# Large attention with its products interleaved on TensorE, and 64-key causal attention on halves of the array

### Which function is being tuned?

```python
q = (x @ Wq + bq).reshape(1, B * N, H, hd)          # 1, 2048, 16, 16
kv = (cond @ Wkv + bkv).reshape(1, -1, 2, H, hd)
k, v = (kv[:, :, 0], kv[:, :, 1])
...
q = _fq_sym(q, axis=-1)
k = _fq_sym(k, axis=-1)
v = _fq_sym(v, axis=2)
attn = jnp.einsum('bhqd,bhkd->bhqk', q, k)
attn = jax.nn.softmax(attn.astype(jnp.float32), axis=-1)
attn = _fq_unsigned(attn, axis=-1)
out = jnp.einsum('bhqk,bhkd->bhqd', attn, v)
```

```python
H, HD = (16, 128)
q = (h @ wq + bq).reshape(b, s, H, HD).transpose(0, 2, 1, 3)   # b = 32, s = 64
k = (h @ wk + bk).reshape(b, s, H, HD).transpose(0, 2, 1, 3)
v = (h @ wv + bv).reshape(b, s, H, HD).transpose(0, 2, 1, 3)
...
q = q * cos + _rotate_half(q) * sin
k = k * cos + _rotate_half(k) * sin
scores = jnp.einsum('bhqd,bhkd->bhqk', q, k) / math.sqrt(HD)
scores = jnp.where(causal[None, None], scores, jnp.finfo(jnp.float32).min)
probs = jax.nn.softmax(scores.astype(jnp.float32), axis=-1)
out = jnp.einsum('bhqk,bhkd->bhqd', probs, v)
...
return out @ wo + bo
```

### What was edited?

In the large attention TensorE's order within a step becomes one maximum product, one score product, four weighing products, four times over, where it was two maximum products and two score products, twice over, and then all 16 weighing products. The maximum products get a ring of three banks in place of two, and the weighed values one bank in place of two; ScalarE no longer waits for a transposing DMA of its own before it writes, and VectorE's copy of the weighed values moves up behind the first maximum of a step. For the first tile of each head the weighing stays in one piece at the end of the step.

In the causal attention the turned tokens are laid out so that 128 neighbours hold two sequences in an order of its own, and a score product covers one sequence: 64 columns of the array by 64 keys, eight in a step for four before, the two of a pair placed on different halves of the array's columns. Mask, softmax and normalisation cover 64 keys a query in place of 128. Two transposes do for four, and the weighted sums are eight products on halves of the array's rows, which write two banks. The projections keep two banks.

```diff
@@ -733,8 +733,9 @@
-    def __init__(self, kit, src, dst, turns, copies_a, copies_v, affine=None):
-        self.kit, self.src, self.dst, self.affine = kit, src, dst, affine
+    def __init__(self, kit, src, dst, turns, copies_a, copies_v, affine=None, pairs=False):
+        self.kit, self.src, self.dst, self.affine, self.pairs = kit, src, dst, affine, pairs
         self.turns, self.copies_a, self.copies_v = turns, copies_a, copies_v
     def tensor(self, e, arrives):
@@ -744,7 +745,11 @@
                 t = b * TPB + i
                 if c == 0:
                     arrives(e, t)
-                m = e.transpose(self.kit.bank(n)[:, i * P:(i + 1) * P], self.src[:, t, c * P:(c + 1) * P], self.kit.ident)
+                out = self.kit.bank(n)[:, i * P:(i + 1) * P]
+                if self.pairs:
+                    pair = self.kit.bank(n)[:, i // 2 * 2 * P:(i // 2 + 1) * 2 * P]
+                    out = pair.rearrange("p (s i n) -> p i s n", s=2, i=2)[:, i % 2]
+                m = e.transpose(out, self.src[:, t, c * P:(c + 1) * P], self.kit.ident)
             m.then_inc(self.turns, 1)
     def place(self, n):
@@ -1170,6 +1175,7 @@
 N_PREP = 3
 RING = 4
 LATE = 6
+MAX_RING = 3
 def heads(ap):
@@ -1342,47 +1348,53 @@
         self.project_tensor(e)
     def attend_tensor(self, e):
         n_steps = len(self.STEPS)
         for n in range(n_steps + LATE):
             for b in range(NBLK):
                 if n < n_steps:
                     self.max_products(e, n, b)
-                if b % 2 == 1 and 2 <= n <= n_steps + 1:
-                    self.score_products(e, n - 2, b // 2)
-            if n >= LATE:
-                self.weigh(e, n - LATE)
+                if 2 <= n <= n_steps + 1:
+                    self.score_products(e, n - 2, b)
+                if n >= LATE and self.STEPS[n - LATE][1] > 0:
+                    self.weigh(e, n - LATE, b)
+            if n >= LATE and self.STEPS[n - LATE][1] == 0:
+                for quarter in range(4):
+                    self.weigh(e, n - LATE, quarter)
     def max_products(self, e, n, b):
         s, (h, t) = self.s, self.STEPS[n]
         u = NBLK * n + b
         if t == 0 and b == 0:
             e.wait_ge((s.stack0, s.stack1)[h % 2], 6 * DMA * (h // 2 + 1))
-        if u >= 2:
-            e.wait_ge(s.maximum, u - 1)
-        e.matmul(self.kit.bank(u % 2), self.stacks[h % 2][0][0:KR, t * P:(t + 1) * P],
+        if u >= MAX_RING:
+            e.wait_ge(s.maximum, u - MAX_RING + 1)
+        e.matmul(self.kit.bank(u % MAX_RING), self.stacks[h % 2][0][0:KR, t * P:(t + 1) * P],
                  self.stacks[h % 2][1][0:KR, b * BANK:(b + 1) * BANK], start=True, stop=True).then_inc(s.max_mm, 1)
-    def score_products(self, e, n, half):
+    def score_products(self, e, n, b):
         s, (h, t) = self.s, self.STEPS[n]
-        u = 2 * n + half
-        if u >= 2:
+        u = 2 * n + b // 2
+        if u >= 2 and b % 2 == 0:
             e.wait_ge(s.weights, u - 1)
-        for b in range(2):
-            m = e.matmul(self.kit.bank(2 + 2 * (u % 2) + b), self.stacks[h % 2][0][0:KR, t * P:(t + 1) * P],
-                         self.stacks[h % 2][1][0:KR, half * HALF + b * BANK:half * HALF + (b + 1) * BANK],
-                         start=True, stop=True)
-        m.then_inc(s.score_mm, 1)
-    def weigh(self, e, n):
+        m = e.matmul(self.kit.bank(3 + 2 * (u % 2) + b % 2), self.stacks[h % 2][0][0:KR, t * P:(t + 1) * P],
+                     self.stacks[h % 2][1][0:KR, b * BANK:(b + 1) * BANK], start=True, stop=True)
+        if b % 2 == 1:
+            m.then_inc(s.score_mm, 1)
+    def weigh(self, e, n, quarter):
         s, (h, t) = self.s, self.STEPS[n]
-        if t == 0 and h >= 2:
-            e.wait_ge(s.raw, h - 1)
-        e.wait_ge(s.whole, n + 1)
-        for j in range(NT):
-            m = e.matmul(self.kit.bank(6 + h % 2)[:, t * HD:(t + 1) * HD], self.probs_t[n % RING][:, j, :],
+        if quarter == 0:
+            if t == 0 and h >= 1:
+                e.wait_ge(s.raw, h)
+            e.wait_ge(s.whole, n + 1)
+        for j in range(4 * quarter, 4 * quarter + 4):
+            m = e.matmul(self.kit.bank(7)[:, t * HD:(t + 1) * HD], self.probs_t[n % RING][:, j, :],
                          self.v_nat[:, j, h * HD:(h + 1) * HD], start=j == 0, stop=j == NT - 1)
-        m.then_inc(s.weighed, 1)
+        if quarter == 3:
+            m.then_inc(s.weighed, 1)
@@ -1463,15 +1475,15 @@
                     self.maximum(e, n, b)
                 if b == 0 and 1 <= n <= n_steps:
                     self.largest(e, n - 1)
-            if n > LATE and self.STEPS[n - LATE - 1][1] == NT - 1:
-                self.copy_raw(e, self.STEPS[n - LATE - 1][0])
+                if b == 0 and n > LATE and self.STEPS[n - LATE - 1][1] == NT - 1:
+                    self.copy_raw(e, self.STEPS[n - LATE - 1][0])
     def maximum(self, e, n, b):
         s, u = self.s, NBLK * n + b
         e.wait_ge(s.max_mm, u + 1)
         if b == 0 and n >= 4:
             e.wait_ge(s.weights, 2 * (n - 3))
-        e.tensor_reduce(self.mx[:, n % 4, b:b + 1], self.kit.bank(u % 2), AX.X, ALU.max).then_inc(s.maximum, 1)
+        e.tensor_reduce(self.mx[:, n % 4, b:b + 1], self.kit.bank(u % MAX_RING), AX.X, ALU.max).then_inc(s.maximum, 1)
     def largest(self, e, n):
         s, m = self.s, self.mx[:, n % 4]
@@ -1482,7 +1494,7 @@
         s = self.s
         e.wait_ge(s.weighed, NT * (h + 1))
         e.tensor_copy(self.raw[:, :, h * HD:(h + 1) * HD],
-                      self.kit.bank(6 + h % 2)[:, 0:D].rearrange("p (t d) -> p t d", t=NT)).then_inc(s.raw, 1)
+                      self.kit.bank(7)[:, 0:D].rearrange("p (t d) -> p t d", t=NT)).then_inc(s.raw, 1)
@@ -1517,14 +1529,14 @@
         self.project_scalar(e)
     def exponentials(self, e, n, half):
         s, (h, t), u = self.s, self.STEPS[n], 2 * n + half
         if half == 0:
             e.wait_ge(s.bias, n + 1)
-            if n >= RING:
-                e.wait_ge(self.crossed(n), DMA * (n // RING))
         e.wait_ge(s.score_mm, u + 1)
         e.activation(self.probs_i[n % RING][:, half * HALF:(half + 1) * HALF],
-                     self.kit.psum[:, (2 + 2 * (u % 2)) * BANK:(4 + 2 * (u % 2)) * BANK], ACT.Exp,
+                     self.kit.bank(3 + 2 * (u % 2), 2), ACT.Exp,
                      bias=self.mx[:, n % 4, 5:6], scale=self.sq[:, t, h:h + 1],
                      accum_out=self.sums[:, half, t, h:h + 1]).then_inc(s.weights, 1)
@@ -1653,7 +1667,10 @@
         cols = loaded("l3_cols", list(A["w_l3_cols"].shape), A["w_l3_cols"])
         self.bias = (cols[:, 8:24], cols[:, 24:40])
         self.rope = loaded("l3_rope", [P, 2, BANK], A["c_rope"])
-        self.mask = loaded("l3_mask", [P, TPB, P], A["c_causal"])
+        self.mask = sbuf("l3_mask", [P, TPB, S])
+        for i in range(2):
+            own = slice(i * S, (i + 1) * S)
+            self.loads.append((self.mask[own], A["c_causal"][own, :, own]))
         self.bv_row = loaded("l3_bv", [P, H3 * HD3], A["L1_ffn_bv"].partition_broadcast(P))
         self.bo_row = loaded("l3_bo", [P, D], A["L1_ffn_bo"].partition_broadcast(P))
         self.yT = sbuf("l3_yT", [P, DC, N_TOK])
@@ -1663,26 +1680,24 @@
         self.rot = [[sbuf(f"l3_{n}{i}", [P, BANK]) for i in range(2)] for n in "qk"]
         self.swap = [sbuf(f"l3_swapped{i}", [P, BANK]) for i in range(2)]
         self.by_cos = [sbuf(f"l3_by_cos{i}", [P, BANK]) for i in range(2)]
-        self.soft = [sbuf(f"l3_soft{i}", [P, TPB, P]) for i in range(2)]
+        self.soft = [sbuf(f"l3_soft{i}", [P, TPB, S]) for i in range(2)]
         self.small = [sbuf(f"l3_small{i}", [P, 2, TPB]) for i in range(2)]
-        self.pT = [sbuf(f"l3_pT{i}", [P, BANK]) for i in range(2)]
+        self.pT = [sbuf(f"l3_pT{i}", [P, 2, P]) for i in range(2)]
         self.oT = [sbuf(f"l3_oT{i}", [P, BANK]) for i in range(2)]
         self.ln = Norm(kit, kit.x, h3, self.s.steps, self.s.roots)
         self.ln1 = Norm(kit, h3, self.y, self.s.steps1, self.s.roots1)
         self.turned = Turned(kit, self.y, self.yT, self.s.turns, self.s.copies_a, self.s.copies_v,
-                             (cols[:, 0:2], cols[:, 2:4]))
+                             (cols[:, 0:2], cols[:, 2:4]), pairs=True)
         self.STEPS = [(b, h) for b in range(NBLK) for h in range(H3)]
         self.last = last = len(self.STEPS)
-        proj, att = [], []
-        for n in range(-2, last + 3):
-            proj += [("q", n)] if 0 <= n < last else []
-            att += [("turn", n - 2)] if 0 <= n - 2 < last else []
-            att += [("score", n - 1)] if 0 <= n - 1 < last else []
-            proj += [("k", n)] if 0 <= n < last else []
+        proj = []
+        for n in range(-2, last):
+            proj += [("q", n), ("k", n)] if n >= 0 else []
             proj += [("v", n + 2)] if n + 2 < last else []
-            att += [("attend", n - 2)] if 0 <= n - 2 < last else []
         self.proj_place = {what: u for u, what in enumerate(proj)}
```

(65 more changed lines are left out.)

### What does the profiler show before the change?

The page is one execution under the profiler, slowest core; times in us unless marked ns, Lnnn a source line. Parts: engine busy times, 40 slices in busy tenths (PEclk is TensorE's granted clock), DMA queues, the critical chain, the costliest instruction groups (busy, mean ns, idle before and its releaser), DMA issues.

```text
span 3257.5 us, 51668 instructions
## 1 busy us (share of the span) xinstructions
PE 2714.2 (83%) x19391; PEld 1598.4 (49%) x19394; DVE 2085.3 (64%) x4390; ACT 1539.0 (47%) x2916; POOL 1011.9 (31%) x1084
## 2 busy tenths in 40 slices
PE   3999895588888888759999999794799965478999
PEld 1555454244344444335666666553576742234556
DVE  8887316788888888755666666546555559534221
ACT  1545212388888888715666666320233336221110
POOL 4220011477777777702232332201221213000000
PEclk9999898799999999959999999797899987888999
DMA  4432000144444444330000000100322310020000
GB/s 112 76 73 40 30 1 18 26 99 103 101 101 97 103 102 101 82 128 1 1 1 1 1 1 1 38 1 21 63 57 52 62 52 1 1 76 0 7 7 13
DMA packets 376137, 150.38 MB, mean 46 GB/s; under 512 B 282160, under 2 KB 370352, under 8 KB 374896
## 3 DMA queue, kind: packets, MB, share of 16 engines
q1 hardware_dynamic: 375888, 147.09, 20.1%
HBM read 58.16 MB, written 15.47 MB: 23 GB/s over the span
## 4 chain that ended last, share of the span: by engine, by line
PE 59%; DVE 25%; DMA 7%; issue 3%; POOL 3%; SPq 2%; ACT 1%; POOLq 0%; DVEq 0%; ACTq 0%
DVE l_mx L1474 11%; PE psum L969 10%; PE psum L1737 7%; PE psum L985 6%; PE psum L1362 5%; PE psum L298 3%; PE psum L1729 3%; PE psum L1774 3%; PE psum L1371 3%; PE psum L1383 3%; PE psum L279 2%; PE psum L1746 2%; DMA l_max_dram<-l_nmaxt 2%; DVE l_nmax L348 2%; PE psum L1763 2%
## 5 line engine op out<-in xcount | busy, mean ns | idle before, releaser
L1474 DVE TENSOR_REDUCE l_mx<-psum 128x1 f32<-128x512 f32 x1024 | 652.3, 683 | 100.5 <-PE psum L1362 100.0
L1526 ACT ACTIVATE l_probs_i<-psum,l_mx,l_sq 128x1024 uint8<-128x1024 f32 x512 | 616.0, 1203 | 75.1 <-PE psum L1371 61.9
L1627 POOL CAST l_probs_t<-l_probs_x 128x2048 bf16<-128x2048 uint8 x256 | 483.6, 1890 | 79.6 <-DMA l_probs_x<-l_probs_i 66.7
L422 ACT ACTIVATE l_probs<-psum 128x512 f32<-128x512 f32 (+1 forms) x512 | 250.7, 541 | 380.1 <-PE psum L282 215.6
L348 DVE TENSOR_REDUCE l_nmax<-psum 128x2 f32<-128x512 f32 (+1 forms) x512 | 293.5, 612 | 126.4 <-PE psum L265 98.9
L969 PE MATMUL psum<-l_yT,l_up 128*128 128x512 f32 (+2 forms) x640 | 289.1, 599 | 1.7 <-issue 0.9
L1876 ACT ACTIVATE l_swapped<-psum,l_cols 64x512 f32<-64x512 f32 x256 | 174.6, 682 | 227.5 <-PE psum L1737 224.3
L1362 PE MATMUL psum<-l_stack0k,l_stack0q 96*128 96x512 bf16 x512 | 179.9, 392 | 65.5 <-DVE l_mx L1474 34.5
L1817 DVE SCALAR_TENSOR_TENSOR l_by_cos<-psum,l_cols,l_rope 128x512 f32<-128x512 f32 x128 | 96.1, 751 | 196.7 <-ACT l_swapped L1876 191.1
L1362 PE MATMUL psum<-l_stack1k,l_stack1q 96*128 96x512 bf16 x512 | 175.5, 383 | 52.5 <-DVE l_mx L1474 34.8
L1931 POOL TENSOR_TENSOR l_q<-l_by_cos,l_swapped 128x512 f32<-128x512 f32 x64 | 81.4, 1271 | 385.6 <-DVE l_swapped L1819 385.6
(11 more groups left out here) (349 smaller groups left out, 4954.1 us busy)
## 6 DMA issues: line engine op xcount, KB each, us to landing
l_q_stack<-l_parts_dram SPq DMA_DIRECT2D x192, 64.0 KB
l_k_stack<-l_parts_dram SPq DMA_DIRECT2D x192, 64.0 KB
l_probs_x<-l_probs_i SPq DMA_TRANSPOSE x256, 2.7
l_parts_dram<-l_parts0q SPq DMA_DIRECT2D x16, 192.0 KB, 2.0
l_parts_dram<-l_parts0k SPq DMA_DIRECT2D x16, 192.0 KB, 4.6
l_parts_dram<-l_parts1q SPq DMA_DIRECT2D x16, 192.0 KB, 2.0
l_parts_dram<-l_parts1k SPq DMA_DIRECT2D x16, 192.0 KB, 4.6
x_res<-x SPq DMA_DIRECT2D x4, 512.0 KB, 5.7
```

The source lines that it names most:

```text
L422: e.activation(self.probs[m % 6][:, a, :], self.kit.bank(3 + u % 3)[:, 0:2 * w], ACT.Exp).then_inc(s.weights, 1)
L1474: e.tensor_reduce(self.mx[:, n % 4, b:b + 1], self.kit.bank(u % 2), AX.X, ALU.max).then_inc(s.maximum, 1)
L1526: e.activation(self.probs_i[n % RING][:, half * HALF:(half + 1) * HALF], self.kit.psum[:, (2 + 2 * (u % 2)) * BANK:(4 + 2 * (u % 2)) * BAN ...
L1627: e.tensor_copy(self.probs_t[n % RING].rearrange("p (c two) n -> p c two n", two=2), pairs).then_inc(s.whole, 1)
```

### How fast was the old version?

| what | value |
|---|---|
| median time of 3 runs | 3261.41 us |
| profiled execution: its time, span | 3259.3 us, 3257.5 us |
| granted TensorE clock, whole span | 0.932 |
| TensorE, VectorE, ScalarE, GpSimd busy | 83%, 64%, 47%, 31% |
| large attention: first to last start of L1474 | 625.5 to 1364.6 us, 256 steps |
| in it, 820 to 1400 us: TensorE busy, clock | 486.30 us, 0.97 |
| causal attention: first to last start of L1826 | 1486.5 to 2059.0 us, 64 steps |
| near it, 1640 to 2100 us: TensorE busy, clock | 444.88 us, 0.97 |

### Faster or slower?

Slower: a run takes 7.2% more time than it did.

The changed kernel takes 3492.97 us (median of 4 runs, 3488.92 to 3494.47) against 3256.23 us for the kernel before (4 runs, 3249.88 to 3263.70): a ratio of 1.0724 with a 95% interval of 1.0694 to 1.0754. The profiled executions have spans of 3490.8 and 3257.5 us, 233.3 us apart.

A forecast was written before the change was run, and what follows sets the result against it. The prediction took ScalarE to bound the large attention's step and TensorE to be never idle for long in the causal one. Its sum was 3261 - 46 (48 saved, 2 left for the single bank) - 20 = 3195 us, range 3148 to 3232.

The forecast's parts named there:

- The weighing comes earlier, but the widened weights have some us to spare.: Large attention: claimed that weighing earlier in the step is covered by slack in the widened weights; no cost was put on it.
- 2 x 1.35 = 2.70 us, 48 us saved: Large attention: ScalarE's two exponentials, 1.35 us apart, set the step; 0.19 us saved, times 256.
- the 2.47 us that the prediction had computed for it: Large attention: VectorE's four maxima and the small one could go round in about 2.47 us.
- The 84% that TensorE was said to be busy: Large attention: TensorE busy 84% of the stage, 2.42 us a step, so it should keep VectorE and ScalarE fed.
- The 2 us set aside for the single bank of weighed values: Large attention: the single bank costs a little at each of 16 heads; 2 us left for it.
- 20 us were forecast, 0.32 us in each of 64 steps: Causal attention: transposes about 0.22 us and scores 0.1 us shorter a step, weighing unchanged.
- The rival named for a slower kernel: Causal weighing 0.86 us longer (+41 us net), large-attention step 2.95 us (+15 us): 3317 us; chance of slower 0.04.

### Why was the prediction wrong?

The prediction said 3195 us, 3148 to 3232, with 91% for faster. It was 3493 us. The main cause is one wait: with the new order a weighing product in the first head of the large attention stopped TensorE for 1.89 us, up to 649.42 us of the span. Its clock fell from 2.4 to 1.2 GHz in that wait, and it stayed there for the rest of the large attention, so that a step took 3.80 us in place of 2.89. With nothing changed but the six transfers of each head's stacks, spread over six steps so that no transposing DMA has to queue behind all of them, the changed kernel took 3151.4 us: 342 us less, and 3.4% faster than the kernel before, which took 3262.6 us beside it. That is one run, but 342 us is far beyond the spread of 14 us that the kernel before shows over four runs.

Point by point:

- **"The weighing comes earlier, but the widened weights have some us to spare."** This is the step that failed. The slack was read in the steady state. In the first head's third step SyncE's queue gets the six transfers of the next head, 4.5 us of issue, ahead of a transposing DMA. GpSimd, which widens the weights that this DMA turns, then waited 3.72 us for it, and TensorE 1.89 us for GpSimd. The kernel before has that delay too (a wait of 3.07 us on GpSimd), and none of it reaches TensorE. The change took away what had covered it: the weighing moved up by three quarters of a step and steps at full clock fell to 2.4 to 2.5 us. Weighing at the end of the step again, with the short steps, did not cover it either: waits of up to 0.89 us were left, the clock fell at 773 us, and the kernel took 3425.7 us.
- **The clock was taken for granted.** The sum used durations at the clock granted before (1.00 from 900 to 1360 us) and had no term for losing it. A wait of 1.89 us would have cost 2 us by itself; through the clock it cost the stage 338 us (3.80 less 2.48 us, 256 times). At 1.2 GHz a 512-column product starts every 0.43 us in place of 0.215, eight of them and the weighing need 3.84 us a step, and TensorE, which had time to spare, becomes what sets the step. Three waits of TensorE put in far into the stage, some 10 us in all, show that this is cause and effect: they brought the kernel with spread transfers from 3151 to 3366 us, and the kernel before from 3255 to 3416 us, and in both the clock was low from there to the end of the stage.
- **That the stage gains at full clock was right, and its size was taken too small.** The prediction let ScalarE set the step at 2 x 1.35 = 2.70 us, 48 us saved. At full clock the step is 2.48 us, 105 us saved (739.1 less 634.1 us). Its 1.35 us from one exponential to the next were taken for ScalarE's own pace. They were not: in the changed kernel at full clock exponentials start 1.18 us apart (at 639.76, 640.94 and 642.12 us of its timeline). What held them 1.35 us apart in the old order is not shown. VectorE is what sets the step, at the 2.47 us that the prediction had computed for it and set aside, with ScalarE close behind (busy 438.93 and 432.40 of 440 us). The 84% that TensorE was said to be busy in this stage were read up to 1400 us, past its end; from 900 to 1360 us it is 394.70 of 460 us, or 86% and 2.48 us a step. The 2 us set aside for the single bank of weighed values do not show: in the steady part TensorE never waits for more than 0.65 us.
- **The causal attention: no gain in the step that the sum was made of.** 20 us were forecast, 0.32 us in each of 64 steps, and 4.2 us came (572.5 to 568.3 us). But the steady step went the other way, from 9.10 to 9.14 us, which is some 2 us lost. What was won lies at the ends of the stage: the first three of the 63 intervals between maskings are 3.8 us shorter together, and the last two 2.7 us. Part of the first is the clock, which was still partly low there in the kernel before (0.84 over its first 10 us of the stage) and at 1.00 in the changed one. So the sign of this term came out right by luck.
  From one group's start to the next, scores went from 0.90 to 0.61 us and the transposes from 0.43 to 0.31 us, 0.41 us less together. The key projection, the values' projection and the output products took 0.1 us longer each (1.82, 1.81 and 1.83 us for 1.72, 1.71 and 1.73), and the weighing 0.15 us longer (1.04 for 0.89), 0.45 us more together. All four stand beside a change between halves and the whole array; the query projection, which has whole-array products on both sides, kept its 1.72 us. The ring of two banks for the projections is not what costs this: the weight load for the values' projection waits 0.40 us for VectorE, but the product that needs it starts 0.43 us after the one before, as inside the projection. Why a change between halves and the whole array costs 0.1 us was not tried.
- **The rival named for a slower kernel was a different one**: the loads of the halves make the weighing of the causal attention 0.86 us longer and late score products give a step of 2.95 us in the large one, 3317 us. Neither came: the weighing grew by 0.06 us (0.15 us to the next group's start), and at full clock the step is 2.48 us. The clock was nowhere among the rivals, and the 4% for slower had no term for it.
- **Without the fall the forecast would have held, in part by luck.** 3151.4 us, with the transfers spread, lies just inside 3148 to 3232 us. The large attention gained 57 us more than forecast, and the causal one 16 us less.

The Trainium skill has on its page "TensorE: Matmul & The Clock Gate", section "What's actually happening", that the throttled state is the default and activity releases it. The fall in a wait of 1.89 us agrees with that here. That being busy brings the clock back does not, as "busy" is shown in a trace: 920 us at 100% busy and 1.2 GHz. In the section "Seeing it yourself" the same page of the Trainium skill warns that on trn2 the gate's trace events have been unreliable, and that it has been seen "stuck at K=1/4 for 50+µs". Here the low level is half, and it held from its fall to the end of the stage, 590 us or more, in six kernels. It was no error of the trace: the products' durations (0.59 and 0.63 us for 0.38) and the kernels' times went with it.

What keeps the clock low is narrowed but not fully told. After the fall it did not return while each step had weighing products: 16 in four pieces, 16 in one piece, the old order, or, in the kernel with spread transfers and the three waits, one product of 16 columns after every eight of 512 columns for eight steps (3368.0 us). With none at all in the same eight steps it was back 5.6 us after the last weighing product had started, and stayed when they came back (3192.4 us). The start of the stage says the same without any added edit: the stage begins at 1.2 GHz, and in the kernel before, the changed one and every other that was run, the clock came up before the first weighing product (in the changed kernel at 632 us, with the first weighing at 641.79 us). So the weighing products keep it low. What about them does it (their 16 columns, their loads of 128 columns, or their 128 rows beside 96) was not tried.

### What carries over to other kernels?

Before tightening an order of instructions, look for the one late arrival that the slack of the old order swallows: read the waits of the engines upstream (here GpSimd on its DMA, once a head), not only those of the engine that is reordered, and look at the first round as well as the steady state. Read a stage at half clock for what ended just before the clock fell, and where short products stand among long ones, as here, price a possible stall of TensorE at the whole rest of the stage, not at its own length. Compare the start of a step's next group, not only the busy time of the group that was changed: in the causal attention the scores' gain of 0.29 us a step was gone in the groups beside them. And if one queue issues both bulk transfers and small urgent ones, spread the bulk ones: here that alone turned 7% slower into 3% faster.

### What was not expected of the hardware?

- TensorE shown busy 100% for 920 us was granted 1.2 GHz throughout, while with the same products at 2.4 GHz, in the kernel with spread transfers, it was busy 98% of the time.
- In the kernel with one-piece weighing a wait of TensorE of 0.89 us up to 651.51 us left the clock up, and one of the same length up to 772.67 us came just ahead of its fall. The first even followed another wait, of 0.33 us, less than 2 us earlier; the second had none over 0.12 us in the 7 us before it. So the length of the waits does not tell the two apart.
- Sixteen passes of 64 columns on halves of the array's columns took 0.69 us where eight of 128 took 1.06; sixteen on halves of its rows took 1.11 us where eight of 128 columns took 1.05. The group behind each of the two took 0.1 us longer than before.
